# A causal convolution in a fused transformer kernel: inputs as weights in four column groups, Toeplitz rows streamed

## The edit

`convolve` takes four channels at a time. A channel's input (128 time steps x 32 batches) is the weights, in one of four groups of 32 columns of TensorE, and the channel's Toeplitz rows are streamed, 512, 384, 256 and 128 columns for the four blocks of time. The result has rows (channel, batch) and columns of time; VectorE masks it, TensorE transposes it back in four pieces, and ScalarE copies it into `y_t`. The tokens in `y_t` are then in the order channel, batch. So the residual rows are stored to DRAM in that order in `attend_own`, loaded again in `convolve`, and the output is stored with four transfers for each tile. In `convolve` the reloads of Toeplitz rows are issued ahead of the tables of `feed_forward`, each when the group of four that used the slot is done.

```diff
@@ -144,6 +144,7 @@
         m.k_dram = scratch("k_dram", [2, B, D, HALF * S])
         m.v_dram = scratch("v_dram", [2, B, HALF, S, D])
         m.lag_dram = scratch("lag_dram", [S, L + P])
+        m.x_dram = scratch("x_dram", [TILES, P, DM])
 
 
         m.qb = sbuf("qb", [P, 2 * HQ * S])
@@ -1253,6 +1254,7 @@
     out_ready, x_ready = sem("out_ready4"), sem("x_ready")
     masked = sem("um_masked")
     um_turned, um_copied = sem("um_turned"), sem("um_copied")
+    m.x_stored = sem("x_stored")
     PARTS = 16 * 4
 
     BLOCKS_V, BLOCKS_P, BLOCKS_A = range(0, 4), range(4, 6), range(6, 8)
@@ -1266,9 +1268,18 @@
             sp.dma_start(m.lag_dram[:, 0:L].rearrange("s (a b) -> a s b", a=SA), lags[0:SA, :].rearrange("p (s b) -> p s b", s=S)).then_inc(lag_out, 16)
             sp.dma_start(m.lag_dram[:, L:L + P], zero[0:S, :]).then_inc(lag_out, 16)
             sp.wait_ge(lag_out, 32)
+            def store_x(tile):
+                sp.wait_ge(masked, tile + 1 + LEAD)
+                for b in range(BPT):
+                    sp.dma_start(m.x_dram[:, :, :].rearrange("t (g b) n -> (t g) b n", b=B)[:, tile * BPT + b, :], m.x[b * S:(b + 1) * S, tile, :]).then_inc(m.x_stored, 16)
+
+            for tile in range(TILES - 2):
+                store_x(tile)
             sp.wait_ge(made, 3 * TILES + LEAD)
             for i in range(TOEP):
                 toeplitz(sp, m, i, i)
+            for tile in range(TILES - 2, TILES):
+                store_x(tile)
 
         @block.gpsimd
         def _(pool):
@@ -1595,10 +1606,10 @@
 
 
     sem = m.sem
-    RING = 8
-    rev = m.wk[:, 0:KT]
-    mask = m.wk[:, 128:128 + KT * B].rearrange("p (k b) -> p k b", k=KT)
-    rev_in = sem("rev_in")
+    OUTS = 4
+    lens_i = m.wk[:, 0:1].bitcast(I32)
+    from_column = m.wk[:, 1:2]
+    y_rows = m.wk[:, 128:128 + 2 * DM].rearrange("p (j n) -> p j n", j=2)
 
     o = m.own_from
     raw = m.big[:, o:o + KT * DM]; o += KT * DM
@@ -1607,28 +1618,26 @@
     m.b_base = m.big[:, o:o + DM]; o += DM
     m.b_router = m.big[:, o:o + EXP]
     m.ffn_in = sem("ffn_in")
+    m.x_back = sem("x_back")
+    lens_in = sem("lens_in5")
     weights_in, high_ready, low_ready = sem("ffn_weights_in"), sem("ffn_high_ready"), sem("ffn_low_ready")
-    convolved, copied, order = sem("convolved"), sem("conv_copied"), sem("vector_order5")
+    convolved, order = sem("convolved"), sem("vector_order5")
+    rows_masked, rows_turned, rows_copied = sem("rows_masked"), sem("rows_turned"), sem("rows_copied")
     u_t = m.um_t.rearrange("p k (s b) -> p k s b", b=B)
-    y_t = m.y_t.rearrange("p k (b s) -> p k b s", b=B)
 
     with nc.Block() as block:
         @block.sync
         def _(sp):
-            sp.dma_start(rev, t["consts"][:, C_REV:C_REV + KT]).then_inc(rev_in, 16)
+            for g in range(BPT):
+                sp.dma_start(lens_i[g * B:(g + 1) * B, :], bass.AP(t["lens2"].tensor, 0, [[1, B], [1, 1]])).then_inc(lens_in, 16)
             sp.dma_start(raw, t["w_base"].rearrange("p k n -> p (k n)")).then_inc(weights_in, 16)
+            for i in range(S - TOEP):
+                sp.wait_ge(convolved, i // BPT + 1)
+                toeplitz(sp, m, TOEP + i, i)
             for dst, src in ((m.w_rl, t["w_rl"]), (m.lora_b, t["lora_b"]), (m.b_base, row_of(t["b_base"], DM)), (m.b_router, row_of(t["b_router"], EXP))):
                 sp.dma_start(dst, src).then_inc(m.ffn_in, 16)
-            for i in range(S - TOEP):
-                sp.wait_ge(convolved, i + 1)
-                toeplitz(sp, m, TOEP + i, i)
-
-        @block.scalar
-        def _(act):
-            act.wait_ge(weights_in, 16)
-            for piece in range(KT):
-                cols = slice(piece * DM, (piece + 1) * DM)
-                nc.scalar.activation(exact(m.base_high[:, cols]), raw[:, cols], ACT.Copy).then_inc(high_ready, 1)
+            sp.wait_ge(m.x_stored, 16 * TILES * BPT)
+            sp.dma_start(m.x, m.x_dram.rearrange("t p n -> p t n")).then_inc(m.x_back, 16)
 
         @block.gpsimd
         def _(pool):
@@ -1640,36 +1649,58 @@
 
         @block.tensor
         def _(pe):
-            with pe.Fori(0, S // TOEP) as it:
-                for group in range(TOEP // RING):
-                    for d in range(KT):
-                        for i in range(RING):
-                            slot = group * RING + i
-                            s = TOEP * it + slot
-                            if d == 0:
-                                pe.wait_ge(m.toep_in[slot], 16 * it + 16)
-                                pe.wait_ge(copied, s + 1 - RING + LEAD)
-
-                            ins = nc.tensor.matmul(bank(m, i)[:, d * B:KT * B], m.toep[:, slot, L - (d + 1) * P:L - d * P],
-                                                   u_t[:, 0:KT - d, bass.ds(s, 1), :].rearrange("p k o b -> p k (o b)"),
-                                                   start=(d == 0), stop=(d == KT - 1), skip_group_check=True)
-                            if d == KT - 1:
-                                ins.then_inc(convolved, 1)
+            def products(q):
+                if q >= OUTS:
+                    pe.wait_ge(rows_masked, q - OUTS + 1)
+                for g in range(BPT):
+                    s = BPT * q + g
+                    pe.wait_ge(m.toep_in[s % TOEP], 16 * (s // TOEP) + 16)
+                for k in range(KT):
+                    for g in range(BPT):
+                        s = BPT * q + g
+                        ins = nc.tensor.matmul(bank(m, q % OUTS)[g * B:(g + 1) * B, 0:L - k * P], u_t[:, k, s, :], m.toep[:, s % TOEP, k * P:L],
+                                               start=(k == 0), stop=(k == KT - 1), skip_group_check=True)
+                ins.then_inc(convolved, 1)
+
+            def turn_rows(q):
+                pe.wait_ge(rows_masked, q + 1)
+                if q >= 2:
+                    pe.wait_ge(rows_copied, q - 1)
+                for k in range(KT):
+                    ins = nc.tensor.transpose(bank(m, OUTS + q % 2)[:, k * P:(k + 1) * P], y_rows[:, q % 2, (KT - 1 - k) * P:(KT - k) * P], m.ident)
+                ins.then_inc(rows_turned, 1)
+
+            for q in range(TILES):
+                products(q)
+                if q >= 1:
+                    turn_rows(q - 1)
+            turn_rows(TILES - 1)
 
         @block.vector
         def _(dve):
-            dve.sem_inc(copied, LEAD)
             link = link_on(dve, order)
-            dve.wait_ge(rev_in, 16)
-
-            link(nc.vector.tensor_tensor(mask, rev.unsqueeze(2).broadcast_to([P, KT, B]), m.lens2.unsqueeze(1).broadcast_to([P, KT, B]), ALU.is_lt))
-            with dve.Fori(0, S // RING) as it:
-                for i in range(RING):
-                    s = RING * it + i
-                    dve.wait_ge(convolved, s + 1)
-                    nc.vector.tensor_tensor(y_t[:, :, :, bass.ds(s, 1)].rearrange("p k b o -> p k (b o)"),
-                                            bank(m, i)[:, 0:KT * B].rearrange("p (k b) -> p k b", k=KT), mask, ALU.mult).then_inc(copied, 1)
-            dve.wait_ge(copied, S + LEAD)
+            dve.wait_ge(lens_in, 16 * BPT)
+            link(nc.vector.tensor_scalar(from_column, lens_i, -1.0, float(L), ALU.mult, ALU.add))
+            for q in range(TILES):
+                dve.wait_ge(convolved, q + 1)
+                if q >= 2:
+                    dve.wait_ge(rows_turned, q - 1)
+                nc.vector.scalar_tensor_tensor(y_rows[:, q % 2, :], m.keys, from_column, bank(m, q % OUTS), ALU.is_ge, ALU.mult).then_inc(rows_masked, 1)
+            dve.wait_ge(rows_masked, TILES)
+
+        @block.scalar
+        def _(act):
+            def copy_rows(q):
+                act.wait_ge(rows_turned, q + 1)
+                nc.scalar.activation(m.y_t[:, :, q * P:(q + 1) * P], bank(m, OUTS + q % 2).rearrange("p (k n) -> p k n", k=KT), ACT.Copy).then_inc(rows_copied, 1)
+
+            act.wait_ge(weights_in, 16)
+            for piece in range(KT):
+                cols = slice(piece * DM, (piece + 1) * DM)
+                nc.scalar.activation(exact(m.base_high[:, cols]), raw[:, cols], ACT.Copy).then_inc(high_ready, 1)
+            for q in range(TILES):
+                copy_rows(q)
+            act.wait_ge(rows_copied, TILES)
 
 
 def feed_forward(nc, t, m):
@@ -1787,6 +1818,7 @@
             tt, ts = nc.vector.tensor_tensor, nc.vector.tensor_scalar
             link = link_on(dve, order)
             dve.wait_ge(m.ffn_in, 16 * 4)
+            dve.wait_ge(m.x_back, 16)
             def route_weights(tile, j):
                 dve.wait_ge(routed, tile + 1 + LEAD)
                 z, w = logits[:, j, :], weights[:, j, :]
@@ -1810,7 +1842,7 @@
                 row = m.x[:, bass.ds(tile, 1), :].rearrange("p o n -> p (o n)")
                 link(tt(rest[:, j, :], row, m.b_base, ALU.add))
                 dve.wait_ge(summed, tile + 1 + LEAD)
-                dve.wait_ge(out_done[j], 16 * it + 16)
+                dve.wait_ge(out_done[j], 16 * BPT * it + 16 * BPT)
```

(9 more changed lines are left out.)

## What the kernel has to compute

```python
x = x + attn(paged_attention(x, ...))
x = x + ffn(conv(x, length, ...))

def conv(u, length, ...):              # u: 32 batches, 32 channels, 512 steps
    mask = arange(512) < length[:, None]
    u_m = u * mask[:, None, :]
    kernel = 2 * real(einsum('hn,hnl->hl', Cs, exp(P)))      # one row of 512 per channel
    y = irfft(rfft(u_m, n=1024) * rfft(kernel, n=1024))[..., :512]
    y = y + u_m * D[:, None]
    return y * mask[:, None, :]

def ffn(x):
    base_out = x @ W_base.T + b_base
    weights = sparsemax(x @ W_router.T + b_router)           # 8 experts
    h = einsum('bsd,edr->bser', x, lora_A)
    return base_out + einsum('bser,bse,ero->bso', h, weights, lora_B)
```

## The kernel as it stood

| | before |
|---|---|
| median of 3 runs | 1448.34 us |
| the profiled execution's own time | 1449.27 us |
| its span in the trace | 1447.5 us |
| PE (TensorE matmuls) busy | 1368.3 us (95%) |
| PEld (TensorE weight loads) busy | 1116.3 us (77%) |
| DVE (VectorE) busy | 955.1 us (66%) |
| ACT (ScalarE) busy | 819.8 us (57%) |
| POOL (GpSimd) busy | 754.5 us (52%) |
| `convolve`, by its products | 1372.4 to 1401.3 us |
| transfers in the 113 us from 1335 us | 12.40 MB |

### One profiled run, no edit

One profiled execution on the slowest core, in us unless ns is written; L12 is line 12 of the kernel. 1 busy time (PEld: TensorE's weight loads), 2 busy tenths in 40 slices (PEclk: granted clock), 3 DMA queues, 4 the chain that ended last, 5 costly groups with the idle time before them and its releaser, 6 DMA issues. The chain is left out here.

```text
span 1447.5 us, 30485 instructions
## 1 busy us (share of the span) xinstructions
PE 1368.3 (95%) x8272; PEld 1116.3 (77%) x8272; DVE 955.1 (66%) x2588; ACT 819.8 (57%) x2122; POOL 754.5 (52%) x970
## 2 busy tenths in 40 slices
PE   7999999989999999999999999998989988999698
PEld 6878888868888888888878788887868865666496
DVE  4678878857666766676766676676960027888427
ACT  4689999866556655665655566655322325445312
POOL 1277777884555555555555565654756631212022
PEclk9999999989999999999999999999999999999899
DMA  7543434356787788888888888882111150000441
GB/s 225 146 146 109 138 112 116 123 149 198 229 249 226 239 241 246 236 246 234 244 232 234 241 236 246 237 245 63 45 44 44 51 196 3 0 0 0 131 153 58
DMA packets 246425, 228.39 MB, mean 158 GB/s; under 512 B 29200, under 2 KB 209584, under 8 KB 244592
## 3 DMA queue, kind: packets, MB, share of 16 engines
q1 hardware_dynamic: 216080, 134.70, 32.0%
q0 software_dynamic: 30304, 93.20, 21.4%
HBM read 200.44 MB, written 27.34 MB: 157 GB/s over the span
## 5 line engine op out<-in xcount | busy, mean ns | idle before, releaser
L249 POOL DMA_INDIRECT gathered_values<-in_v,idx_now x256 | 260.7, 1018 | 115.2 <-issue 60.2
L860 DVE CUSTOM_DVE_ANT_0 wk<-psum,wk 128x544 f32<-128x544 f32 x256 | 185.4, 724 | 187.9 <-PE psum L772 180.6
L891 ACT ACTIVATE wk<-psum 128x512 f32<-128x512 f32 x256 | 152.9, 597 | 242.8 <-PE psum L778 241.6
L792 PE MATMUL psum<-wk,gathered_values 128*128 128x128 f32 x2048 | 271.2, 275 | 3.5 <-DMA gathered_values<-v_dram 2.3
L792 PEld LDWEIGHTS psum<-wk,gathered_values 128*128 128x128 f32 x2048 | 248.8, 192 | 5.2 <-DMA gathered_values<-v_dram 3.4
L414 POOL TENSOR_SCALAR roped<-raw,wk 128x128 f32<-128x128 f32 x320 | 192.3, 618 | 96.7 <-DVE raw L596 96.4
L885 ACT ACTIVATE wk<-wk,small 128x544 f32<-128x544 f32 x256 | 191.7, 749 | 28.3 <-DVE small L864 4.1
L771 PE MATMUL psum<-gathered_keys,qb 128*128 128x288 f32 x512 | 172.0, 418 | 17.2 <-DMA gathered_keys<-in_kT 12.4
L628 PE MATMUL psum<-w_high,x_high 128*128 128x512 f32 x384 | 157.7, 411 | 9.1 <-DVE w_low L537 9.1
L778 PE MATMUL psum<-ident,wk 128*128 128x128 f32 x1024 | 154.3, 273 | 0.6 <-DVE wk L840 0.6
L772 PE MATMUL psum<-gathered_keys,qb 128*128 128x256 f32 x512 | 153.2, 381 | 0.0
(11 more groups left out here) (253 smaller groups left out, 2558.4 us busy)
## 6 DMA issues: line engine op xcount, KB each, us to landing
gathered_keys<-in_kT SPq DMA_DIRECT2D x1024, 64.0 KB
q_dram<-stage_q SPq DMA_DIRECT2D x64, 256.0 KB, 2.3
qb<-q_dram POOLq DMA_DIRECT2D x64, 256.0 KB
gathered_values<-in_w SPq DMA_DIRECT2D x11, 1024.0 KB, 5.7
wo_raw<-in_wo SPq DMA_DIRECT2D x32, 256.0 KB, 2.7
big<-lag_dram SPq DMA_DIRECT2D x32, 256.0 KB, 5.2
v_dram<-stage_v SPq DMA_DIRECT2D x64, 64.0 KB, 1.8
k_dram<-stage_q SPq DMA_DIRECT2D x16, 256.0 KB, 2.5
```

Of the source, the lines that this page charges most:

```text
L249: pool.indirect_dma_start(out=value_block(m, half, k), out_offset=None, in_=t["v"].rearrange("a g k n -> (a g k) n"), in_offset=bass.Indir ...
L792: ins = nc.tensor.matmul(out_bank(j // HALF)[:, r * P:(r + 1) * P], value_block(m, slot, k)[:, r * D:(r + 1) * D], probs_t[:, j % 2, k * P ...
L860: nc.vector.tensor_tensor_reduce(out=masked[:, j % 2, :], in0=scores_bank(j), in1=mask[:, j // HK, :], scale=1.0, scalar=-3.0e38, op0=ALU. ...
L891: nc.scalar.activation(probs_t[:, j % 2, :], turned_bank(), ACT.Copy).then_inc(p_copied, 1)
```

## On the chip

The edit hardly moved the run time (-0.32%).

| | before | after |
|---|---|---|
| median of 22 runs each | 1448.68 us | 1444.88 us |
| range of the runs | 1444.72 to 1455.27 us | 1439.09 to 1449.78 us |
| the profiled execution's own time | 1449.27 us | 1442.36 us |
| its span in the trace | 1447.5 us | 1440.6 us |

The kernel became faster by 0.32%: the ratio is 0.9968, with a 95% interval of 0.9957 to 0.998, which is 2.9 to 6.2 us of 1448.68 us. The two spans differ by 6.9 us, but 3.9 us of that is there before the last transposes of `attend_own` begin (1370.35 us before, 1366.47 us after). The first store of lags, ahead of any instruction that the change touched, already stands at 1201.29 us in one trace and at 1197.55 us in the other.

What follows compares the result with a forecast made beforehand. The prediction took the changed convolution stage to be bound by transfers, ending 9.5 us earlier with 2 us given back: 1448.3 - 9.5 + 2 = 1440.8 us. It forecast 1440.5 us, 8 in 10 between 1436 and 1446.5 us.

Steps and rivals of the forecast that it cites:

- The prediction's one way to a slower kernel: Convolution: column groups don't overlap when weights change at each product; stage 39 us, kernel 1460 us; slower given 0.07.
- TensorE's work, "14 us": Convolution: eight groups of four channels ask TensorE for 8 x 1.73 = 14 us, products plus 0.66 us of transposes each.
- The 1.07 us: Convolution: price of 1280 streamed columns in each of four column groups, taken from score products of the attention stage.
- the limit that the transfers set: Convolution: 5.2 MB of w_base and last rows take 13 to 17 us from 1374 us, last row about 1389 us.
- The 3 us taken for the work behind the last row: Convolution's end: product, mask, transposes and copy of the last group add 3 us, so the stage ends near 1392 us.
- what is given back: After the convolution: 1 us for late tables and residual rows, about 1 us for stores, clock nothing net; +2 us.
- The four stores for each tile: Kernel's end: four stores for each output tile instead of one lengthen the last store by about 1 us.
- The wait for the residual rows: Before VectorE's routing: tables and residual rows come behind the reloads, at about 1398 us; taken as 1 us.
- Nothing net: TensorE idles while waiting for reloads, so its granted clock may be low again, as after the old convolution; no change counted.

## Afterwards

### Why the prediction was right in direction and twice too large

The prediction gave 1440.5 us, 7.8 us less than before; the change brought 3.8 us (1448.68 to 1444.88 us, interval 2.9 to 6.2), inside the range of 1436 to 1446.5 us. That the time lay in the range is owed to its width of 10.5 us: two terms of the sum and the engine that sets the stage were wrong, as follows.

**The main cause.** The convolution stage became 5.15 us shorter (28.89 to 23.74 us from its first product to its last transpose), because four channels' products run at once in four column groups: their instructions start 7 ns apart. 2.1 us of that was lost again elsewhere, most of it in the four stores for each output tile and a longer time at low clock. The proof of the first half is the kernel that differed only in the order of its products: issued channel by channel, the products of four channels took 6.9 us instead of 2.2, and the kernel 1481.8 us, in one execution. The Trainium skill's page "TensorEngine Tiling (Array Packing)", under "Key Properties", says that tiles operate independently and can load weights and multiply in parallel; this trace agrees, with 2.2 us against 6.9 us by the order alone.

**Right: the column groups overlap.** The prediction's one way to a slower kernel was that they would not, with 39 us for the stage and 1460 us. They do when consecutive products go to different column groups. The risk was real, but it hangs on the order of issue: channel by channel the stage took 59.3 us.

**Wrong: TensorE's work, "14 us".** This was the prediction's work for eight groups of four channels, and with it the stage was to be bound by transfers. It was read from rows that count instructions: 32 in 1.93 us were taken as 32 products, where the code issues 16, each as two instructions. Likewise the old stage had 128 products and not 256. The columns cost twice what was taken: 2.2 us a group instead of 1.07. (The 1.07 us don't follow from the 0.24 us for four products of 256 columns either; five times that is 1.2 us.) The eight groups keep TensorE for 8 x 2.88 = 23 us of the 23.74, and it, not the transfers, sets the stage. Without the 16 reloads of Toeplitz rows (channels 16 to 31 used the rows of 0 to 15) the kernel took 1442.9 us, a ratio to before of 0.9971 as against 0.9968 with them. Transfers cost the changed kernel one wait of 0.4 us, ahead of its fifth group.

**Also wrong: the limit that the transfers set, 17 us from the first product to the last row and 20 us in all.** Even with the columns at the predicted price the stage would have ended late. With two of the four blocks of time left out, which halves the streamed columns, the last group waited for its rows until 19.9 us after the first product, and the stage took 22.7 us. So of the 4 us by which the stage was forecast too short (19.6 us between the start at 1372.4 us and the end at 1392 us, against 23.7), about 3 us are this limit and 1 us the doubled price of the columns. When the tables and the residual rows were held back as well until the last product was done, the last group began at 19.5 us, so the sharing with later transfers, a natural suspicion, isn't the reason. The landings show what is. In the changed kernel the reloads landed 0.67 us apart from 1377.9 to 1388.0 us, which is 256 KB at 390 GB/s, within the 301 to 398 GB/s that were reckoned with. But the 1 MB of `w_base` ahead of them, issued at 1370.3 us, took 5.6 us to land, and the first reload another 2.1 us. From that issue to the last row it was 17.7 us instead of 15. The 3 us taken for the work behind the last row were right: 2.9 us with half the columns.

**Roughly right: what is given back.** The four stores for each tile were taken to cost about 1 us at the end; they cost 1.2 us (3.84 us from the last addition to the end instead of 2.65), and with one store it was 2.60 us again. The wait for the residual rows, put at 1 us, did not come: the rows landed 12.3 us after their issue at 1383.2 us, at 1395.5 us, and VectorE waited for TensorE's first routing product until 1397.1 us. Instead the start of the stage took 0.3 us more, and the feed-forward layer up to its last addition 0.5 us more, which fits its longer time at low clock. The clock fell at 1394 us, after TensorE had been idle from 1392.6 us, and stayed at half until 1401 us; before the change it was low in that layer from its start at 1402.7 us to 1408.4 us, for 5.7 us against 6.9 us. "Nothing net" was therefore a little kind.

### What to carry to other kernels

Before a group of rows is used as a price, divide its instruction count by what the code issues: f32 products show as two instructions here, and a factor of two hides in every mean. Where weights are narrow, put consecutive products into different column groups; the order is the whole gain (2.2 us against 6.9 us). Price the next limit too: here halving the streamed columns shortened the stage by only 1.1 us, because the rows weren't there. And where a profile names an engine that had long been done as the end of a wait, look when the transfers landed that the instruction also waits for: the 0.4 us ahead of the fifth group were put down to VectorE and belonged to a reload.

### What the runs showed of the hardware

- The granted clock can fall to half in the short idle time ahead of a stage. TensorE was idle for about 2 us before its first product of the convolution; in the profiled execution of the changed kernel, and in three of six others of kernels nearly the same, the clock stayed full there. In the three where it fell (1.6 and 1.5 us ahead of the first product, when TensorE had been idle for 0.3 us, and 0.6 us after it), the first 64 instructions took 7.05, 7.13 and 6.20 us instead of 4.51 us. That is 1.7 to 2.6 us of one execution, a third to a half of the gain of the stage, and may be a part of why the times of one kernel spread over 10 us. Whether the stage of before, of which there is one profile, is hit in the same way is open.
- Channel by channel, neighbouring channels still overlap a little at the change of column group: four channels took 6.9 us, the starts of two 1.53 us apart, where one channel's columns alone take 2.2 us. 4 x 2.2 us = 8.8 us would be the price without any overlap, an estimate from the 2.2 us that one channel's columns take when four run at once.
- With half the columns, 2.9 MB of tables and residual rows, issued behind 5.2 MB of weights and reloads, delayed the last group by at most 0.4 us (it began 19.9 us after the first product with them, 19.5 us when they were held back; one execution each).
